# A two-layer graph network on one core: unrolled loops become hardware loops, and the wait that frees a PSUM bank moves from VectorE to TensorE

## The chip, the cores and the metric

One Trainium2 chip, one core of it. The metric is the device time of the whole kernel in microseconds (us). The kernel before takes 10904.62 us, the median of three runs (10894.75 to 10924.91).

## The reference

12,500 nodes with 256 features in fp32. 212,500 edges (100,000 in both directions and one loop per node) are sorted by their target node. Two layers follow, each a graph attention and a mixture of experts:

```python
h = (x @ W).reshape(N, HEADS, HEAD_DIM)
e = leaky_relu(a_src[src] + a_dst[dst], 0.2)
e = exp(e - segment_max(e, dst)[dst])
alpha = e / segment_sum(e, dst)[dst]
out = segment_sum(alpha[:, :, None] * h[src], dst)
```

The first attention has 4 heads and the second has 8. The first mixture has 8 experts (two hidden layers each, weighted by a softmax over all), the second picks 2 of 4 experts by scores that another small attention over 131,072 edges gives. What the change touches most is `out`: for each edge a row `h[src]` is fetched, weighted, and summed over the edges of one target.

## The kernel before, in words

Each stage is a block in which five programs, one per engine, run side by side and meet only at semaphores. SP issues direct DMAs, POOL issues indirect ones (gathers), PE is TensorE, DVE is VectorE, ACT is ScalarE. The order of work on each engine is written out by hand.

**sum_messages** (tiles named g0sm in the first layer, g1sm in the second) handles the sorted edges in 1760 tiles of 128 edges, one edge per partition. SPAN = 32 tiles are a block (`T` in the code), so there are N = 55 blocks; a block's rows lie in one of two slots `a`, and LOT = 4 tiles are a lot, the unit in which POOL, ACT and SP proceed. For tile `u` of block `k`:

- POOL `gather` (L1244) fetches 128 rows of `htab` into `slot[a][:, u, :]`. The slot must be free: the lot of block k-2 must have been summed (`summed`).
- ACT `rows_to` (L1273, L1277) builds a 0/1 matrix `to` that sends each edge of the tile to its target's row. ACT `pick` (L1291) copies the attention terms of a whole block once all 32 gathers have landed.
- DVE `message` (L1497) multiplies the row by its weight in place and signals `msg_ready`.
- PE `add_up` (L1351) multiplies `to` with the messages into PSUM bank `sump[u % 4]` and signals `summed`. An fp32 matmul shows as two MATMUL records.
- DVE `add` (L1520) adds the sum carried from tile u-1 (`now`) to that bank's contents and signals `added`. So a bank is free for tile u+4 once `added` has counted tile u.

LEAD says how many tiles `message` runs ahead of `add`: DVE's order is message(u), add(u-3), message(u+1), add(u-2), and so on. VectorE instructions wait on their own results by semaphore: add(u) reads what add(u-1) wrote, and message(u) waits for `added` up to tile u-4. The initial memset counts BANKS = 4 into `added`.

The weights of block k are computed by DVE in 15 pieces (`weigh(s)`, s = 0 to 14, short scans and transposes). They are placed one by one between the messages of the second half of block k-1 (function `both`), with `weigh(17)` after message 1 of block k. PE serves them between its own matmuls: `turn_in(k)` (two or four transposes, L1326) stands behind add_up(15) of block k-1, `turn_back(k)` (L1334, L1338) stands behind add_up(30) of block k-1, and `correct(k)` (L1344) stands behind add_up(1) of block k. DVE waits for `turn_in` in weigh(0) (L1400), ACT for `turn_back` (L1282, whose result releases message(0) of block k), and DVE for `correct` in add(0) (L1506).

SP stores every finished lot of `now` to DRAM (`keep_lots`, L1221) and loads each block's indices and marks.

**mix_experts** (f0, the first mixture) and **expert_outputs** (f1, the second) go over the nodes in 25 chunks of 512. Their PE programs are almost nothing but fp32 matmuls with 512 or 256 columns (L2249, L2296, L2551, L2569).

All loops over blocks and chunks are Python loops: each iteration's instructions stand in the program with constant semaphore counts and addresses.

Of the kernel before, what the change touches and what calls it, by code (L numbers as in the profile page):

```python
# [31 lines left out]
LOT = 4  # L32
# [3 lines left out]
class Ctx:  # L36
# [650 lines left out]
class EdgeSums:  # L687
# [113 lines left out]
    def load(self, sp, g, col, n):  # L801

        if g > 0:
# [346 lines left out]
def sum_messages(nc, K, name, tiles, H, table, lay, sums, room, beside):  # L1150
# [4 lines left out]
    LOTS, LEAD, BANKS, RING = T // LOT, 3, 4, 4  # L1155
# [5 lines left out]
    with Ctx(nc, name) as c:  # L1161
# [30 lines left out]
        with nc.Block() as block:  # L1192

            @block.sync
            def _(sp):
# [13 lines left out]
                def again(a, k, turn):  # L1209
                    sp.wait_ge(landed[a], turn * (16 * T) + 16 * T)  # L1210
                    load_src(a, k)
                    if k > 2:
# [18 lines left out]
                for i in range(N // 2 - 1):  # L1231
# [10 lines left out]
            def _(pool):  # L1242
# [18 lines left out]
                for i in range(N // 2 - 1):  # L1261
# [5 lines left out]
            def _(act):  # L1267
# [38 lines left out]
                for i in range(N // 2 - 1):  # L1306
# [15 lines left out]
            def _(pe):  # L1322
# [48 lines left out]
                for i in range(N // 2 - 1):  # L1371
# [12 lines left out]
            def _(dve):  # L1384
# [114 lines left out]
                def add(a, k, u, alone=False):  # L1499
                    before = now[:, (u - 1) % (HELD * LOT), :]  # L1500
                    if u == 0 or alone:
                        dve.wait_ge(added, k * T + u + BANKS)
# [9 lines left out]
                    if u % LOT == 0:  # L1512
                        s = u // LOT % HELD
                        if u // LOT < HELD:
                            if k > 0:
# [37 lines left out]
                for i in range(N // 2 - 1):  # L1553
# [6 lines left out]
                for u in range(T - LEAD, T):  # L1560
                    add(1, N - 2, u, True)
# [6 lines left out]
                for u in range(T - LEAD, T):  # L1568
                    add(0, N - 1, u, True)
# [527 lines left out]
def mix_experts(nc, K, name, acc, H, bias, xin, xout, beta, lifted, w, order, spare, sums):  # L2097
# [12 lines left out]
    with Ctx(nc, name) as c:  # L2110
# [25 lines left out]
        with nc.Block() as block:  # L2136

            @block.sync
            def _(sp):
# [9 lines left out]
                for i in range(0, order.chunks):  # L2149
                    load(i)  # L2150
                order.keep(sp)
                for i in range(order.chunks, NCH - 2):
# [39 lines left out]
            def _(act):  # L2192
# [34 lines left out]
                for i in range(0, NCH - 2):  # L2227
# [5 lines left out]
            def _(pe):  # L2233
# [8 lines left out]
                def arrived(q, i):  # L2242
                    if i == 0:
# [61 lines left out]
                for i in range(1, order.LOCAL):  # L2305
                    step(i, CHUNK, CHUNK)
                for j in range(0, order.PB):
                    step(j * 2 + order.LOCAL, CHUNK, CHUNK, j)
                    step(j * 2 + (order.LOCAL + 1), CHUNK, CHUNK)
                for i in range(order.chunks, NCH - 2):  # L2310
# [5 lines left out]
            def _(dve):  # L2316
# [82 lines left out]
                for i in range(at + 1, at + 3):  # L2399
# [35 lines left out]
def expert_outputs(nc, K, name, xin, z, w, edges, room):  # L2435
# [12 lines left out]
    with Ctx(nc, name) as c:  # L2448
# [14 lines left out]
        with nc.Block() as block:  # L2463

            @block.sync
            def _(sp):
# [20 lines left out]
                for g in range(0, NG - 2):  # L2487
# [13 lines left out]
            def _(act):  # L2501
# [31 lines left out]
                for g in range(0, edges.NG - 2):  # L2533
# [5 lines left out]
            def _(pe):  # L2539
# [36 lines left out]
                for i in range(0, NCH - 2):  # L2576
# [5 lines left out]
            def _(dve):  # L2582
# [37 lines left out]
                for t in range(0, NG // 2 - 1):  # L2620
# [336 lines left out]
```

## Time and profile before

| | |
|---|---|
| profiled execution, time / span | 10894.75 / 10892.6 us |
| sum_messages, first layer (600 to 3255 us) | 2655 us, 48.3 us per block |
| mix_experts, main part (3255 to 5000 us) | 1745 us |
| sum_messages, second layer (5870 to 8525 us) | 2655 us, 48.3 us per block |
| expert_outputs and the router's edges (8900 to 10560 us) | 1660 us |
| TensorE clock granted, mean over the span | 0.799 |

How to read it: a clock of 1.0 is TensorE's full 2.4 GHz, 0.5 is 1.2 GHz; a value between is a mixture of the two over the stretch. Busy times of PE are modelled, start times are recorded. A timeline row gives start, duration, engine, source line, operation, tiles, and in brackets how long the engine had been idle and what ended that.

### The profile page before, as it was taken

What the parts mean: (1) busy time and instruction counts of PE and PEld (TensorE: products, weight loads), DVE (VectorE), ACT (ScalarE), POOL (GpSimd) and SP (SyncE); (2) the same over time, 40 slices, a digit from 0 to 9 for tenths busy, and PEclk for the clock granted to TensorE, in tenths of its full rate; (3) what the DMA queues carried; (4) which work ended last, traced back from release to release, by engine and by line L of the source; (5) the groups of instructions that cost most, each with busy time, mean ns of one, the idle gap of its engine ahead of it and who ended that gap; (6) DMA issues with size and microseconds to landing.
All of it is one profiled execution on the core that took longest, in us unless ns stands there. A gap on an engine that the chain in (4) does not pass through costs nothing. (4 is left out here: it accounts for less than half of the span.)

```text
span 10892.6 us, 84556 instructions
## 1 busy us (share of the span) xinstructions
PE 7447.7 (68%) x22835; PEld 4341.2 (40%) x22835; DVE 5944.9 (55%) x16847; ACT 3449.5 (32%) x7448; POOL 5187.1 (48%) x5326
## 2 busy tenths in 40 slices
PE   1535665565659999998775665666666468888865
PEld 0422322222325555554453232332333345555544
DVE  8956666666665333333225777777777732222234
ACT  0323333333333333332223333333333432222223
POOL 0156666666641000003225666666666555556552
PEclk9767677777779999998887766677766669999987
DMA  3156665656550000001225555655655422222237
GB/s 105 58 163 188 187 189 185 188 187 187 187 177 26 24 24 24 24 25 30 16 32 184 190 187 186 191 188 186 189 186 184 147 73 55 55 53 58 55 101 230
DMA packets 665277, 1340.13 MB, mean 123 GB/s; under 512 B 202515, under 2 KB 401278, under 8 KB 664034
## 3 DMA queue, kind: packets, MB, share of 16 engines
q0 software_dynamic: 238688, 579.40, 20.7%
q1 hardware_dynamic: 399488, 729.67, 19.3%
q10 hardware_dynamic: 26626, 25.65, 0.7%
q8 instruction: 185, 3.03, 0.1%
q14 instruction: 290, 2.38, 0.1%
HBM read 710.23 MB, written 636.81 MB: 124 GB/s over the span
## 5 line engine op out<-in xcount | busy, mean ns | idle before, releaser
L1351 PE MATMUL g1sm_sump<-g_acc,g1sm_to 128*128 128x264 f32 x3520 | 1566.2, 563 | 976.5 <-DVE g_acc L1497 430.3
L1351 PE MATMUL g0sm_sump<-g_acc,g0sm_to 128*128 128x260 f32 x3520 | 1507.1, 542 | 1029.2 <-DVE g_acc L1497 444.1
L1244 POOL DMA_INDIRECT g_acc<-htab,g1sm_src x1760 | 1729.8, 983 | 920.0 <-issue 601.0
L1244 POOL DMA_INDIRECT g_acc<-htab,g0sm_src x1760 | 1712.5, 973 | 929.3 <-issue 554.3
L1497 DVE TENSOR_TENSOR g_acc<-g_acc 128x256 f32<-128x256 f32 x3520 | 1465.1, 416 | 371.2 <-remote 122.0
L1351 PEld LDWEIGHTS g1sm_sump<-g_acc,g1sm_to 128*128 128x128 f32 x3520 | 728.5, 252 | 1758.3 <-issue 1143.3
L1351 PEld LDWEIGHTS g0sm_sump<-g_acc,g0sm_to 128*128 128x128 f32 x3520 | 702.1, 244 | 1780.7 <-issue 1087.8
L797 POOL DMA_INDIRECT re_rerows<-rtab,re_resrc x1024 | 988.7, 966 | 687.5 <-PE f_yp L2569 335.8
L2381 DVE SCALAR_TENSOR_TENSOR g_acc<-f_yp,f_wgt,g_acc 128x256 f32<-128x256 f32 x784 | 342.6, 478 | 1379.1 <-PE f_yp L2296 1168.3
L1520 DVE SCALAR_TENSOR_TENSOR g_acc<-g_acc,g0sm_side,g0sm_sump 128x260 f32<-128x260 f32 x1705 | 813.6, 477 | 318.2 <-remote 138.4
L1520 DVE SCALAR_TENSOR_TENSOR g_acc<-g_acc,g1sm_side,g1sm_sump 128x264 f32<-128x264 f32 x1705 | 818.9, 480 | 179.3 <-remote 74.2
L2551 PE MATMUL f_hp<-k_arena 128*128 128x512 f32 (+1 forms) x1600 | 769.2, 633 | 199.9 <-ACT k_arena L2517 141.8
L2162 POOL DMA_DIRECT2D x<-g_acc x25 | 20.0, 799 | 1858.7 <-DVEq L2390 1694.5
L1273 ACT ACTIVATE g1sm_to<-k_iota,g1sm_side 128x128 f32<-128x128 f32 x1760 | 559.2, 388 | 862.5 <-PE g1sm_sump L1351 565.7
L2296 PE MATMUL f_yp<-k_arena 128*128 128x256 f32 x3136 | 722.2, 384 | 121.6 <-ACT k_arena L2217 111.7
L1273 ACT ACTIVATE g0sm_to<-k_iota,g0sm_side 128x128 f32<-128x128 f32 x1760 | 559.2, 388 | 776.1 <-remote 351.6
L2602 DVE TENSOR_TENSOR k_arena<-f_yp,k_arena 128x512 f32<-128x512 f32 x196 | 133.3, 690 | 1192.2 <-PE f_yp L2569 690.1
L2249 PE MATMUL f_h2p<-k_arena 128*128 128x512 f32 (+1 forms) x1600 | 735.9, 604 | 39.0 <-ACT k_arena L2217 30.0
L2569 PE MATMUL f_yp<-k_arena 128*128 128x256 f32 x3136 | 704.7, 382 | 25.0 <-issue 21.0
L2296 PEld LDWEIGHTS f_yp<-k_arena 128*128 128x128 f32 x3136 | 599.8, 192 | 284.3 <-ACT k_arena L2217 121.9
L2249 PE MATMUL f_h1p<-k_arena 128*128 128x512 f32 (+1 forms) x1600 | 710.2, 587 | 0.0
L2217 ACT ACTIVATE k_arena<-f_h2p,f_shift,f_scale 128x512 f32<-128x512 f32 (+1 forms) x400 | 307.0, 769 | 1206.1 <-PE f_h2p L2249 1031.2
(458 smaller groups left out, 9229.2 us busy)
## 6 DMA issues: line engine op xcount, KB each, us to landing
sums<-g_acc SPq DMA_DIRECT2D x440, 528.0 KB
sums<-g_acc SPq DMA_DIRECT2D x440, 520.0 KB
z<-k_arena SPq DMA_DIRECT2D x96, 512.0 KB
k_arena<-z SPq DMA_DIRECT2D x33, 1024.0 KB
g_acc<-htab,g0sm_src POOLq DMA_INDIRECT x1760
g_acc<-htab,g1sm_src POOLq DMA_INDIRECT x1760
x<-g_acc POOLq DMA_DIRECT2D x48, 512.0 KB, 3.4
re_rerows<-rtab,re_resrc POOLq DMA_INDIRECT x1024
```

The costliest lines, as they stand in the source:

```text
L797: nc.gpsimd.indirect_dma_start(self.rows[:, u, :], None, self.table, bass.IndirectOffsetOnAxis(ap=self.src[:, u:u + 1], axis=0))\
L1244: nc.gpsimd.indirect_dma_start(slot[a][:, u, :], None, table, bass.IndirectOffsetOnAxis(ap=src[a][:, u:u + 1], axis=0)).then_inc(landed[a] ...
L1273: ab = nc.scalar.activation(to[s][:, u, :], K["iota"][:, :], ACT.Abs, bias=mark[a][:, q * LOT + u:q * LOT + u + 1])
L1351: nc.tensor.matmul(sump[u % BANKS][:, 0:W], to[u // LOT % RING][:, u % LOT, :], slot[a][:, u, 0:W], start=True, stop=True).then_inc(summed, 1)
L1497: tt(m, m, slot[a][:, u, WC].unsqueeze(2).to_broadcast([P, H, D]), ALU.mult).then_inc(msg_ready, 1)
L1520: stt(out=now[:, u % (HELD * LOT), :], in0=before, scalar=keep[a][:, u:u + 1], in1=sump[u % BANKS][:, 0:W], op0=ALU.mult, op1=ALU.add).the ...
L2217: nc.scalar.activation(hs[e % 2][:, m, 0:J * P], pp[m][:, 0:J * P], ACT.Relu, bias=shift[:, l, e, m:m + 1], scale=scale[:, l, e, m:m + 1])\
L2249: mm = nc.tensor.matmul(pp[m][:, 0:J * P], ws[:, e, k, m * P:(m + 1) * P], rhs[:, k, 0:J * P], start=(k == 0), stop=(k == KC - 1))
L2296: mm = nc.tensor.matmul(yp[j // 2][:, j % 2, :], h2s[e % 2][:, k, j * P:(j + 1) * P], wos[:, e, k, :], start=(k == 0), stop=(k == KC - 1))
L2381: m = nc.vector.scalar_tensor_tensor(out=row, in0=yp[q][:, j % 2, :], scalar=wgt[:, j, e:e + 1], in1=row, op0=ALU.mult, op1=ALU.add)
L2551: mm = nc.tensor.matmul(hp[m][:, 0:J * P], w1s[:, e, k, m * P:(m + 1) * P], xT[:, k, 0:J * P], start=(k == 0), stop=(k == KC - 1))
L2569: mm = nc.tensor.matmul(yp[j // 2][:, j % 2, :], hs[e % 2][:, k, j * P:(j + 1) * P], w2s[:, e, k, :], start=(k == 0), stop=(k == HC - 1))
```

## The change

Three things are changed, none of which alters a computed value.

1. The loops over blocks and chunks become hardware loops on SP, POOL, ACT, PE and DVE. Semaphore counts and DMA addresses inside them are computed in registers from the loop's counter. The loop helper asks for a prefetch hint for the backward branch.
2. `message` no longer waits for `added`. Instead PE's `add_up` waits for it, beside `msg_ready`, and every `add` waits for its predecessor, where before only add(0) and the last ones of the two last blocks did.
3. LEAD becomes 4: DVE's order is message(u), add(u-4), message(u+1), add(u-3).

```diff
+def loop(eng, start, stop):
+    return eng.bass.Fori(start, stop, engines=(eng.engine,), hint_back_edge=True)
...
-    LOTS, LEAD, BANKS, RING = T // LOT, 3, 4, 4
+    LOTS, LEAD, BANKS, RING = T // LOT, 4, 4, 4
...
-                for i in range(N // 2 - 1):
+                with loop(sp, 0, N // 2 - 1) as i:
                     again(1, i * 2 + 3, i)
                     again(0, i * 2 + 4, i + 1)
...
                     pe.wait_ge(msg_ready, k * T + u + 1)
+                    pe.wait_ge(added, k * T + u + 1)
                     nc.tensor.matmul(sump[u % BANKS][:, 0:W], to[u // LOT % RING][:, u % LOT, :], slot[a][:, u, 0:W],
                                      start=True, stop=True).then_inc(summed, 1)
...
-                for i in range(N // 2 - 1):
+                with loop(pe, 0, N // 2 - 1) as i:
                     both(0, 1, i * 2 + 1)
                     both(1, 0, i * 2 + 2)
...
                 def message(a, k, u):
                     if u == 0:
                         dve.wait_ge(exp_ready, k + 1)
-                    dve.wait_ge(added, k * T + u - LEAD + BANKS)
...
-                def add(a, k, u, alone=False):
+                def add(a, k, u):
                     before = now[:, (u - 1) % (HELD * LOT), :]
-                    if u == 0 or alone:
-                        dve.wait_ge(added, k * T + u + BANKS)
+                    dve.wait_ge(added, k * T + u + BANKS)
```

The same replacement of `range` by `loop` is made for POOL, ACT and DVE in sum_messages, for SP, ACT, PE and two iterations of DVE in mix_experts, and for SP, ACT, PE and DVE in expert_outputs. POOL's programs outside sum_messages stay unrolled.

## Rows read from the trace of the kernel before

**Rows 1.** The page: its head, and the granted clock in 40 slices.

```profile
span 10892.6 us, 84556 instructions
PEclk9767677777779999998887766677766669999987
```

**Rows 2.** Windows by stage: us, busy of five engines, granted clock, DMA share, GB/s.

```profile
600.00:3255.00 2655.00, 1550.03 (x3850) 754.84 (x3850) 1727.36 (x5174) 909.93 (x2366) 1712.47 (x1760) 0.71 0.60 185
3255.00:5000.00 1745.00, 1707.00 (x5658) 1025.50 (x5659) 705.57 (x1499) 548.72 (x728) 157.17 (x144) 0.98 0.08 26
5870.00:8525.00 2655.00, 1632.76 (x4066) 806.95 (x4066) 1935.82 (x6037) 935.30 (x2359) 1694.55 (x1723) 0.70 0.59 185
8900.00:10560.00 1660.00, 1431.06 (x4831) 920.09 (x4831) 458.92 (x1497) 413.51 (x585) 960.65 (x995) 0.93 0.22 55
```

**Rows 3.** Groups by line: busy and mean ns of one, idle before.

```profile
L1244 POOL DMA_INDIRECT g_acc<-htab,g0sm_src x1760 | 1712.5, 973 | 929.3 <-issue 554.3 <-PE g0sm_sump L1351 219.0 <-remote 103.0
L1351 PE MATMUL g0sm_sump<-g_acc,g0sm_to 128*128 128x260 f32 x3520 | 1507.1, 542 | 1029.2 <-DVE g_acc L1497 444.1 <-issue 348.9 <-DMA sk_x<-x 172.7
L1497 DVE TENSOR_TENSOR g_acc<-g_acc 128x256 f32<-128x256 f32 x3520 | 1465.1, 416 | 371.2 <-remote 122.0 <-DVE g_acc L1520 77.0 <-issue 39.2
```

**Rows 4.** L1244 by source: who waited for the gathers (us, times).

```profile
  ACT g0sm_asrc L1291: 172.1, 33
  ACT g1sm_asrc L1291: 132.9, 21
```

**Rows 5.** Timeline of DVE, first half of a block.

```profile
1546.04 0.42 DVE L1497 TENSOR_TENSOR g_acc<-g_acc 128x256 f32<-128x256 f32 x1
1546.38 0.48 DVE L1520 SCALAR_TENSOR_TENSOR g_acc<-g_acc,g0sm_side,g0sm_sump 128x260 f32<-128x260 f32 x1
1546.89 0.42 DVE L1497 TENSOR_TENSOR g_acc<-g_acc 128x256 f32<-128x256 f32 x1
```

**Rows 6.** Timeline of DVE, second half of a block, with pieces of weigh.

```profile
1518.86 0.47 DVE L1520 SCALAR_TENSOR_TENSOR g_acc<-g_acc,g0sm_side,g0sm_sump 128x260 f32<-128x260 f32 x1
1519.25 0.47 DVE L1435 TENSOR_TENSOR_SCAN g0sm_fwd<-g0sm_ends,g0sm_cin,g0sm_fwd 128x128 f32<-128x128 f32 x1
```

**Rows 7.** Windows at a half-clock stretch of the first half of a block.

```profile
1544.90:1547.90 3.00, 3.00 (x7) 2.16 (x8) 2.86 (x8) 1.27 (x3) 2.16 (x3) 0.50 0.34 98
```

**Rows 8.** Timeline of all engines around turn_back, message(30) onward.

```profile
1528.96 0.42 DVE L1497 TENSOR_TENSOR g_acc<-g_acc 128x256 f32<-128x256 f32 x1
...
1529.30 0.48 DVE L1520 SCALAR_TENSOR_TENSOR g_acc<-g_acc,g0sm_side,g0sm_sump 128x260 f32<-128x260 f32 x1
1529.43 0.30 PEld L1351 LDWEIGHTS g0sm_sump<-g_acc,g0sm_to 128*128 128x128 f32 x2 [0.56 <-issue]
...
1529.98 0.27 PE L1334 MATMUL g0sm_backp<-k_ident,g0sm_low 128*128 128x128 f32 x1
...
1530.29 0.28 ACT L1282 ACTIVATE g_acc<-g0sm_backp 128x128 f32<-128x128 f32 x1 [8.87 <-issue]
...
1530.73 0.43 DVE L1497 TENSOR_TENSOR g_acc<-g_acc 128x256 f32<-128x256 f32 x1
```

**Rows 9.** Timelines of PE, DVE and POOL around one turn_in.

```profile
1505.58 0.38 PE L1326 MATMUL g0sm_inp<-k_ident,g0sm_asrc 128*128 128x128 f32 x2
1514.79 1.21 PE L1351 MATMUL g0sm_sump<-g_acc,g0sm_to 128*128 128x260 f32 x2 [8.82 <-DVE g_acc L1497]
...
1507.42 0.18 DVE L1396 TENSOR_SCALAR g0sm_innt<-g0sm_cont 128x32 f32<-128x32 f32 x1
1507.50 0.22 DVE L1397 TENSOR_SCALAR g0sm_inn<-g0sm_ends 128x128 f32<-128x128 f32 x1
1514.02 0.29 DVE L1400 SCALAR_TENSOR_TENSOR g0sm_fill<-g0sm_ends,g0sm_inp 128x128 f32<-128x128 f32 x1 [6.29 <-DMA sk_x<-x]
...
1514.73 0.94 POOL L1244 DMA_INDIRECT g_acc<-htab,g0sm_src  x1 [3.40 <-remote]
1515.97 0.94 POOL L1244 DMA_INDIRECT g_acc<-htab,g0sm_src  x1 [0.30 <-issue]
```

**Rows 10.** The page: queues that fetch instructions; one DMA with its time to landing.

```profile
q8 instruction: 185, 3.03, 0.1%
q14 instruction: 290, 2.38, 0.1%
...
x<-g_acc POOLq DMA_DIRECT2D x48, 512.0 KB, 3.4
```

More of the change, by code:

```diff
@@ L801, in load @@
     def load(self, sp, g, col, n):
-        if g > 0:
+        if not isinstance(g, int) or g > 0:
             sp.wait_ge(self.diff_ready, g)
@@ L1260, in _ @@
                         gather(a, u)
-                for i in range(N // 2 - 1):
+                with loop(pool, 0, N // 2 - 1) as i:
                     for r in range(2):
@@ L1305, in _ @@
                 early(0, 0, 0)
-                for i in range(N // 2 - 1):
+                with loop(act, 0, N // 2 - 1) as i:
                     pick(1, i * 2 + 1, i)
@@ L1552, in _ @@
                 early(0, 0)
-                for i in range(N // 2 - 1):
+                with loop(dve, 0, N // 2 - 1) as i:
                     both(0, 1, i * 2 + 1, i)
@@ L1568, in _ @@
                 for u in range(T - LEAD, T):
-                    add(0, N - 1, u, True)
+                    add(0, N - 1, u)
 class Sums:
@@ L2147, in load @@
                     sp.dma_start(x[:, 0:J, :], xv[:, bass.ds(i * CHUNK + CHUNK, J), :]).then_inc(x_in, 16)
-                for i in range(0, order.chunks):
+                with loop(sp, 0, order.chunks) as i:
                     load(i)
                 order.keep(sp)
-                for i in range(order.chunks, NCH - 2):
+                with loop(sp, order.chunks, NCH - 2) as i:
                     load(i)
@@ L2226, in _ @@
                 copy_xT(0)
-                for i in range(0, NCH - 2):
+                with loop(act, 0, NCH - 2) as i:
                     step(i, CHUNK, CHUNK)
@@ L2304, in _ @@
                 step(0, CHUNK, CHUNK)
-                for i in range(1, order.LOCAL):
+                with loop(pe, 1, order.LOCAL) as i:
                     step(i, CHUNK, CHUNK)
-                for j in range(0, order.PB):
+                with loop(pe, 0, order.PB) as j:
                     step(j * 2 + order.LOCAL, CHUNK, CHUNK, j)
                     step(j * 2 + (order.LOCAL + 1), CHUNK, CHUNK)
-                for i in range(order.chunks, NCH - 2):
+                with loop(pe, order.chunks, NCH - 2) as i:
                     step(i, CHUNK, CHUNK)
@@ L2398, in _ @@
                     step(i, CHUNK, CHUNK)
-                for i in range(at + 1, at + 3):
+                with loop(dve, at + 1, at + 3) as i:
                     step(i, CHUNK, CHUNK, True)
@@ L2486, in _ @@
                 edges.load(sp, 0, 0, G)
-                for g in range(0, NG - 2):
+                with loop(sp, 0, NG - 2) as g:
                     step(g + LAG, CHUNK, CHUNK, g)
@@ L2532, in _ @@
                     step(i, CHUNK, CHUNK)
-                for g in range(0, edges.NG - 2):
+                with loop(act, 0, edges.NG - 2) as g:
                     step(g + edges.LAG, CHUNK, CHUNK, g)
@@ L2575, in _ @@
                 turn(0)
-                for i in range(0, NCH - 2):
+                with loop(pe, 0, NCH - 2) as i:
                     step(i, CHUNK, CHUNK)
@@ L2619, in _ @@
                     step(i, CHUNK, CHUNK)
-                for t in range(0, NG // 2 - 1):
+                with loop(dve, 0, NG // 2 - 1) as t:
                     for half in range(2):
```

9 lines of the change are left out of this document (4 added, 5 removed).

## The prediction, made before the changed kernel was run

> **What bounds the kernel now.** I read first the windows by stage, then the groups by line, then timelines of single blocks. Half of the span, 2 x 2655 us, is sum_messages [rows 2], and there the change does most. No engine is full in it: POOL is busy 1712 of 2655 us, DVE 1727 and 1936, PE 1550 and 1633. So the stage is a ring of waits. Its period is 2655 / 55 = 48.3 us per block. Two floors lie under it. POOL needs 32 gathers of 0.973 us [rows 3] with 0.30 us between two [rows 9], 40.7 us. DVE needs 32 messages and adds at 0.85 us a pair (1546.04 to 1546.89) [rows 5], 27 us, plus the weigh pieces, and it waits for PE at three handovers per block: turn_in, turn_back, correct.
>
> The ring turns on one side or the other. In 33 of 55 blocks of the first layer and 21 of 55 of the second, ACT's pick waits for the gathers [rows 4]: in about half of the blocks POOL's chain is the later one, in the other half that of DVE and PE.
>
> One thing in the trace I can describe but not explain. At 1505.58 PE starts the last transpose of turn_in, and DVE, which waits only for it, goes on at 1514.02 [rows 9]; POOL stops for 3.4 us and PE for 8.8 us meanwhile. PE's results are reported late now and then, most where PE has nothing further to start. With 48.3 us against floors of 40.7 us these stalls are what the ring loses. The change doesn't touch their cause as far as I can see, but they are why no number below is sharp.
>
> mix_experts and expert_outputs are bound by PE: busy 1707 of 1745 us and 1431 of 1660 us [rows 2].
>
> **The change part by part.** *The wait moved off message.* Between an add and the message behind it DVE now spends 0.51 us (1546.38 to 1546.89) [rows 5], because message waits for that add's result. Behind an add that nobody waits for, the next instruction starts after 0.39 us (1518.86 to 1519.25) [rows 6]. After the change the wait stands before the next add, and a message of 0.34 us (1546.04 to 1546.38) lies between and covers it. That is 0.12 us for each step in which no weigh piece stands between add and message: the first half of each block, 16 x 110 = 1760 steps. But it pays only when PE keeps up. At half clock PE makes 7 MATMUL records in 3.00 us [rows 7], 0.43 each, 0.86 a step, and that is DVE's old pace. PE's mean clock in the two stages is 0.71 and 0.70 [rows 2], so it is at full clock (0.705 - 0.5) / 0.5 = 41% of the time: 1760 x 0.41 x 0.12 = 87 us gained. Were all steps at full clock, it would be 211 us.
>
> The Trainium skill (VectorE: DVE Perf Modes, The DRAIN you can't avoid) says that a semaphore after each VectorE instruction costs nothing over one after the last only. By that rule this part would gain 0 instead of 87 us; the rows above disagree with it by 0.12 us per step, and I go by the rows.
>
> *LEAD 4 and the wait on PE.* Before, add_up(u) starts 0.47 us after message(u) starts (1528.96 to 1529.43) [rows 8]. After, it also needs add(u-4), which DVE starts 0.34 us after message(u) and which takes 0.48 us; with the 0.05 us between message's end and PE's start that is 0.87 us, 0.40 us later. In full flow this costs nothing, as add(u) is now one step further back (covered by one more message). It is not covered where PE's next work hangs behind add_up: turn_in behind add_up(15), turn_back behind add_up(30). Around turn_back there is no slack: message(30) starts at 1528.96, ACT's exponential at 1530.29, message(0) of the next block at 1530.73 [rows 8], 1.77 us later, and DVE's own two steps would be 2 x 0.85 = 1.70. So 0.40 us is lost at each of two handovers: 2 x 110 x 0.40 = 88 us. At correct, add(0) is one message further back too, so I count nothing.
>
> *Waits as instructions, registers.* PE has a second wait per tile, and all counts come from registers. No row shows a register operation. The nearest is the pace at which DVE starts its shortest instructions, 0.08 us (1507.42 to 1507.50) [rows 9]. In flow I hide these: PE, which issues most, needs 0.08 x 8 = 0.6 us of 0.85 per step, with DVE's engine as cover; without that cover the ring would grow by up to 0.6 x 1760 x 2 = 2100 us, which I exclude because issue and execution overlap on every engine in the timelines. At a handover they stand in line: 2 x 0.08 us, three handovers, 110 blocks, 53 us, between 0 and about 106.
>
> These three go into the chain of DVE and PE: -87 + 88 + 53 = +54 us, and that chain is the later one in half of the blocks: +27 us.
>
> *POOL.* Each of 8 lots per block waits with a computed count, 0.08 us more, if the 0.30 us between gathers doesn't hide it: 8 x 110 x 0.08 = 70 us at most, 0 at least. POOL's chain is the later one in half of the blocks: 35 us.
>
> *Backward branches.* The loops of sum_messages run 26 times, 25 branches taken, in two layers: 50 per engine. Three or four instructions at 0.08 us: 50 x 0.3 = 15 us. The upper bound is a rival below.
>
> *SP* passes its stores, index loads and mark loads (15 DMAs a block) through registers; it is behind, not ahead, of the ring: stores are due four lots later. 0. *The expert stages:* PE starts 5658 + 5659 records in 1745 us [rows 2], one per 0.154 us, twice the 0.08 us, so its queue covers added operations: 5 us for all, up to 45 chunks x 40 waits x 0.08 = 144 us if nothing were covered.
>
> Sum: 27 + 35 + 15 + 5 = +82 us on the profiled execution's own 10894.75 us (span 10892.6 and 2.15 around it): 10977 us. That execution is 9.9 us below the median of the runs shown; I put the time at 10980.
>
> **The rivals.** *DVE's saving prevails (faster).* One mechanism: add_up at the handovers is late anyway, because PE's earlier results are (the stall of rows 9), so the 88 and 53 us vanish behind it, while PE restarts after each such stall at once on an add instead of after add and message, so that even half-clock steps gain. Then 1760 x 0.12 = 211 us in half of the blocks, -106: 10790. It decides if the mean handover wait in the trace is longer than 0.40 us without the new wait. For it: the stall shown. Against: the same stalls stop POOL, whose 40.7 us stay. Chance 0.25.
>
> *It cancels (no change).* Register operations stay hidden and 87 stands against 88: 10895 to 10920. For it: all terms are small and half covered. Against: nothing speaks for a handover with slack. Chance 0.20.
>
> *The branches cost a fetch (clearly slower).* Instructions arrive by DMA: 3.03 + 2.38 MB [rows 10] for 84556 instructions [rows 1], 64 B each, in order. If a taken branch has to wait for its target, the price is a DMA from issue to landing; the nearest row says 3.4 us [rows 10]. One exposed fetch per branch is 50 x 3.4 = 170 us, two engines in turn 340 us; in place of the 15 us this gives 10895 + 67 + 170 = 11132 to 11302. For it: the body of DVE's loop is two blocks long. Against: the hint, and the queue of started work in front of each engine. Chance 0.20.
>
> The Trainium skill (Runtime: NRT & Kernel Launch, Instruction fetch mechanics) states that fetching runs ahead only in order, and that a taken branch to a target outside the two pages held stalls until that page is fetched. It speaks against this change, and its time is that of this rival. No row of the kernel before shows such a branch.
>
> **How the numbers follow.** Forecast, slower by 0.3 to 1.4%: chance 0.35. Two executions tell a change of this kernel from none at about 0.3%, 33 us. Faster 0.25, same 0.20, slower 0.35 + 0.20 = 0.55. The range holds 8 in 10: from 10780 (the fast rival's price) to 11200 (the fetch rival's lower price and half of its second engine).
>
> **What would show it.** Right: DVE's pace in the first half of a block drops from 0.85 to 0.73-0.75 us at full clock and stays at 0.86 at half clock; add_up starts about 0.87 us after its message; period 48.3 to about 49 us; instruction queues move fewer packets. Wrong: the period falls below 47.5 us (fast rival), or an idle time of 2 us and more on DVE or PE appears once per two blocks at the loop's first line (fetch rival), or the pace grows beyond 0.86 us everywhere, which would mean that register operations aren't hidden. The forecast is most easily wrong in the late results of PE: if they change by 1 us per block, that alone is 110 us.

## The result and the profile after

The changed kernel takes 11096.24 us, the median of its runs (11088.75 to 11125.03), against 10904.12 us (10894.75 to 10924.91): ratio 1.0179, 95% interval 1.0162 to 1.0196, so 1.8% slower, +192 us. The forecast was 10980 us, +76 us against this median. Direction and range were right, but the size was less than half of what came. The profiled execution of after took 10998.26 us, 98 us under that median. A second timing of the same kernel (after_again, below) has a profiled execution of 11122.96 us, 17 us above its own median of 11105.64. Stage lengths below come from single profiled executions, and I read only differences that several kernels repeat.

The head of the page after, the clock in 40 slices and the queues that fetch instructions; they answer to [rows 1, 10]:

```profile
span 10996.5 us, 109454 instructions
...
PEclk9756677776769999998886767767667579899987
...
q8 instruction: 50, 0.82, 0.0%
q14 instruction: 102, 0.84, 0.0%
```

There are 24900 more instructions, all of them register and branch operations and separate waits. But the queues that fetch them move 1.66 MB instead of 5.41.

Windows of after by stage, the same stretches as in [rows 2]:

```profile
600.00:3255.00 2655.00, 1507.26 (x3817) 801.92 (x3818) 1628.54 (x5145) 907.07 (x2361) 1759.30 (x1760) 0.70 0.59 184
3255.00:5000.00 1745.00, 1701.52 (x5621) 1019.06 (x5620) 715.49 (x1526) 544.46 (x723) 157.49 (x144) 0.98 0.08 27
5870.00:8525.00 2655.00, 1528.65 (x3962) 795.80 (x3962) 1816.54 (x5902) 919.35 (x2318) 1751.84 (x1735) 0.70 0.58 182
8900.00:10560.00 1660.00, 1372.89 (x4624) 881.89 (x4624) 434.08 (x1366) 394.18 (x552) 952.47 (x985) 0.90 0.21 51
```

mix_experts (second line) is as before; sum_messages (first and third) gets less done in the same stretch; and expert_outputs (last) shows the largest change in clock and in finished matmuls: 4624 PE records instead of 4831, clock 0.90 instead of 0.93. By first and last instruction expert_outputs grew from 1697 us (8847 to 10544) to 1760 us (8897 to 10657); the two sum_messages stages grew by 12 and 37 us. (The second runs from 5821 to 8525 us in before, 2704 us or 49.2 per block; the window of [rows 2] leaves out its first 49 us.) In the profiled execution of after_again the same three stages grew by 99, 47 and 74 us, so what the fast execution of after lacks of the +192 us lies in these stages too.

Groups by line of after, answering to [rows 3]; L1523 is the add:

```profile
L1248 POOL DMA_INDIRECT g_acc<-htab,g0sm_src x1760 | 1759.3, 1000 | 897.8 <-issue 507.9 <-PE g0sm_sump L1356 175.2 <-remote 162.5
L1356 PE MATMUL g0sm_sump<-g_acc,g0sm_to 128*128 128x260 f32 x3520 | 1480.8, 547 | 1074.3 <-issue 514.9 <-DVE g_acc L1523 306.6 <-remote 143.8
L1501 DVE TENSOR_TENSOR g_acc<-g_acc 128x256 f32<-128x256 f32 x3520 | 1437.8, 409 | 119.0 <-ACT g_acc L1286 70.0 <-issue 49.0
L1523 DVE SCALAR_TENSOR_TENSOR g_acc<-g_acc,g0sm_side,g0sm_sump 128x260 f32<-128x260 f32 x1705 | 813.3, 477 | 652.2 <-remote 418.0 <-PE g0sm_sump L1356 112.4 <-issue 111.6
```

The wait has moved as the diff says: the message's idle time fell from 371.2 to 119.0 us, and the add of the first layer now waits 652.2 us, where before it waited 318.2:

```profile
L1520 DVE SCALAR_TENSOR_TENSOR g_acc<-g_acc,g0sm_side,g0sm_sump 128x260 f32<-128x260 f32 x1705 | 813.6, 477 | 318.2 <-remote 138.4 <-PE g0sm_sump L1351 125.7 <-issue 53.6
```

Of the forecast's signs, the faster pace is there in part and the later add_up in full. A timeline of DVE in the first half of a block (message, add, message), answering to [rows 5]:

```profile
1700.41 0.41 DVE L1501 TENSOR_TENSOR g_acc<-g_acc 128x256 f32<-128x256 f32 x1
...
1700.74 0.48 DVE L1523 SCALAR_TENSOR_TENSOR g_acc<-g_acc,g0sm_side,g0sm_sump 128x260 f32<-128x260 f32 x1
...
1701.14 0.42 DVE L1501 TENSOR_TENSOR g_acc<-g_acc 128x256 f32<-128x256 f32 x1
```

That is a pace of 0.73 us, where it was 0.85; 1183 of the 3520 steps run at 0.72 to 0.74. But 467 of these start while the granted clock is 0.5, and there the forecast had the pace stay at 0.86; only 46 steps in all still take 0.84 to 0.87 us, where 1499 did before.

The last message before turn_in with the weight load of its add_up, answering to [rows 8]:

```profile
1704.07 0.42 DVE L1501 TENSOR_TENSOR g_acc<-g_acc 128x256 f32<-128x256 f32 x1
...
1704.99 0.30 PEld L1356 LDWEIGHTS g0sm_sump<-g_acc,g0sm_to 128*128 128x128 f32 x2 [0.43 <-issue]
```

That is 0.92 us, where the forecast had 0.87.

### The profile page after: what moved, and what is told of

Its sections match the earlier page's. It is cut to its first block and busy times, and to the rows that moved or that the text cites. A ratio compares the mean times of both kernels' runs of the same rounds, so it can differ in the third digit from the quotient of the medians.

```text
span 10996.5 us, 109454 instructions
## 1 busy us (share of the span) xinstructions
PE 7338.9 (67%) x22835; PEld 4403.3 (40%) x22835; DVE 5790.1 (53%) x16847; ACT 3448.4 (31%) x7448; POOL 5285.4 (48%) x5326
## 5 line engine op out<-in xcount | busy, mean ns | idle before, releaser
L1356 PE MATMUL g1sm_sump<-g_acc,g1sm_to 128*128 128x264 f32 x3520 | 1496.5, 544 | 1081.4 <-issue 365.8
L1248 POOL DMA_INDIRECT g_acc<-htab,g1sm_src x1760 | 1775.7, 1009 | 916.5 <-issue 511.2
L1356 PE MATMUL g0sm_sump<-g_acc,g0sm_to 128*128 128x260 f32 x3520 | 1480.8, 547 | 1074.3 <-issue 514.9
L1248 POOL DMA_INDIRECT g_acc<-htab,g0sm_src x1760 | 1759.3, 1000 | 897.8 <-issue 507.9
L1501 DVE TENSOR_TENSOR g_acc<-g_acc 128x256 f32<-128x256 f32 x3520 | 1437.8, 409 | 119.0 <-ACT g_acc L1286 70.0
L1356 PEld LDWEIGHTS g0sm_sump<-g_acc,g0sm_to 128*128 128x128 f32 x3520 | 758.2, 255 | 1744.2 <-issue 1323.6
L1523 DVE SCALAR_TENSOR_TENSOR g_acc<-g_acc,g0sm_side,g0sm_sump 128x260 f32<-128x260 f32 x1705 | 813.3, 477 | 652.2 <-remote 418.0
L2384 DVE SCALAR_TENSOR_TENSOR g_acc<-f_yp,f_wgt,g_acc 128x256 f32<-128x256 f32 (+1 forms) x784 | 342.7, 479 | 1379.6 <-PE f_yp L2299 1195.3
L1523 DVE SCALAR_TENSOR_TENSOR g_acc<-g_acc,g1sm_side,g1sm_sump 128x264 f32<-128x264 f32 x1705 | 818.9, 480 | 391.6 <-remote 224.8
```

Of the source, the lines that this page charges most:

```text
L1248: nc.gpsimd.indirect_dma_start(slot[a][:, u, :], None, table, bass.IndirectOffsetOnAxis(ap=src[a][:, u:u + 1], axis=0)).then_inc(landed[a] ...
L1501: tt(m, m, slot[a][:, u, WC].unsqueeze(2).to_broadcast([P, H, D]), ALU.mult).then_inc(msg_ready, 1)
L1523: stt(out=now[:, u % (HELD * LOT), :], in0=before, scalar=keep[a][:, u:u + 1], in1=sump[u % BANKS][:, 0:W], op0=ALU.mult, op1=ALU.add).the ...
L2384: m = nc.vector.scalar_tensor_tensor(out=row, in0=yp[q][:, j % 2, :], scalar=wgt[:, j, e:e + 1], in1=row, op0=ALU.mult, op1=ALU.add)
```

## The experiments

Theories at the start: the forecast's terms (all small, spread over sum_messages); the loops cost everything; the waits cost everything.

**The change in two halves.** waits_only keeps the moved wait, LEAD 4 and PE's wait, with every loop written out. loops_only is the reverse. Where an experiment writes a loop out, its edit is, for each such line:

```
-                with loop(dve, 0, N // 2 - 1) as i:
+                for i in range(0, N // 2 - 1):
```

and where it has the old waits, the edit is, with the other lines of the diff on added put back as they were:

```
-    LOTS, LEAD, BANKS, RING = T // LOT, 4, 4, 4
+    LOTS, LEAD, BANKS, RING = T // LOT, 3, 4, 4
...
-                    pe.wait_ge(added, k * T + u + 1)
...
+                    dve.wait_ge(added, k * T + u - LEAD + BANKS)
                     m = slot[a][:, u, 0:DIM].rearrange("p (h d) -> p h d", h=H)
```

> Changed kernel with every loop written out again: LEAD 4, the self-wait on add_up's own step and PE's extra wait on added stay, no register and no branch. By the forecast's terms -87 us (self-wait off the message) + 44 us (half of the 88 us of later handovers) = -43 us, 10861 us against 10904 (ratio 0.996). Rival W (the later order is what costs: the chain of sums ends one step later at every handover in every block, in both directions and with PE's late results on top): +50 to +150 us, ratio 1.005 to 1.014. Rival L (all of the +192 us is the loops'): -87 to 0 us, ratio 0.992 to 1.000, and the loops alone would then cost as much as or more than the whole change.

> Kernel before with all loops of the change, but its own waits and LEAD 3. By the forecast's terms +27 us (registers at the handovers) + 35 us (POOL's waits) + 15 us (branches) + 5 us (expert stages) = +82 us, 10986 us (ratio 1.0075). Rival L: the loops cost the whole +192 us or more (up to +280 us if the waits save 87): ratio 1.018 to 1.026. Rival W: the loops are nearly free, ratio 1.000 to 1.005.

> Kernel before with the loops of sum_messages alone (two stages of 55 blocks), its own waits, expert stages written out. By the forecast's terms 27 + 35 + 15 = +77 us, 10981 us (ratio 1.007). Rival E (loops cost where the expert stages run): 0 to +30 us. Rival L: the part of the +192 us and more that isn't the expert stages', +100 to +200 us (ratio 1.009 to 1.018).

> Kernel before with the loops of mix_experts and expert_outputs alone, its own waits, sum_messages written out. By the forecast +5 us, 10909 us (ratio 1.0005), since PE's and ACT's waits would cover the registers. Rival E: expert_outputs, whose span grew by 63 us in the profiled execution of the changed kernel while mix_experts grew by 1 us, is where a good third of the price is: +60 to +110 us (ratio 1.0055 to 1.010).

Measured on one chip, the kernel before at 10796.54 us:

| kernel | median us | ratio (95%) | us |
|---|---|---|---|
| waits_only | 10759.90 | 0.9958 (0.9939 to 0.9978) | -45 |
| loops_only | 11104.95 | 1.0284 (1.0259 to 1.0309) | +307 |
| loops_sum | 10959.38 | 1.0144 (1.0121 to 1.0168) | +155 |
| loops_exp | 10947.69 | 1.0130 (1.0106 to 1.0153) | +140 |

(us is the ratio less one, times 10796.54.) The waits are a gain. The loops cost 2.8%, almost equally in the two places, and 155 + 140 is 295 of 307. In the expert stages +5 us had been expected. By their traces mix_experts grew by 8 us over waits_only (2412 to 2420), and expert_outputs by 136 (1632 to 1768).

The chip matters too. The kernel before takes 10797 us on this one and took 10904 us in the first timing, and expert_outputs, whose code waits_only leaves as it was, takes 1632 us here and 1697 us there. Where effects from different chips are added or multiplied below, a gap of some tenths of a percent may be the chips'.

**Where both engines stand still.** One chunk of expert_outputs in loops_exp, a timeline of all engines (in brackets the idle time before). PE's 16 records at L2555 are the four hidden matmul groups of expert 0. The activations at L2521 take their results, and the next expert's matmuls wait for the activations:

```profile
9575.97 7.03 PE L2555 MATMUL f_hp<-k_arena 128*128 128x512 f32 x16
...
9576.76 0.94 POOL L801 DMA_INDIRECT re_rerows<-rtab,re_resrc  x1 [0.30 <-issue]
...
9583.01 0.94 POOL L801 DMA_INDIRECT re_rerows<-rtab,re_resrc  x1 [0.30 <-issue]
...
9592.42 0.95 POOL L801 DMA_INDIRECT re_rerows<-rtab,re_resrc  x1 [0.30 <-issue]
9593.44 0.69 ACT L2521 ACTIVATE k_arena<-f_hp,k_f1b1s 128x512 f32<-128x512 f32 x1 [23.55 <-issue]
9593.67 0.95 POOL L801 DMA_INDIRECT re_rerows<-rtab,re_resrc  x1 [0.30 <-issue]
...
9594.18 3.78 PE L2555 MATMUL f_hp<-k_arena 128*128 128x512 f32 x4 [11.19 <-ACT k_arena L2521]
...
9597.71 2.42 ACT L2521 ACTIVATE k_arena<-f_hp,k_f1b1s 128x512 f32<-128x512 f32 x4 [3.58 <-DMA htab<-g1nt_rows]
```

PE's work of this step ends at 9583.00, and the first activation that needs it starts at 9593.44. From 9583.00 to 9593.44 neither PE nor ACT does anything. What does run is POOL: 21 gathers in a row since 9568.00, all but one of them 1.25 us apart, the last over at 9594.62. The other activations come 3.1 us after that. This is the "late result" of [rows 9], long enough here to be seen whole. As a measure I take the time from the first hidden matmul of a chunk to its first activation, which would be 1.9 us if nothing were late. It is read from the start times of the two in each chunk's timeline. Its median over 25 chunks is 8.1 us in before, 6.8 in waits_only and 16.7 in loops_exp (16.8 in after).

So there were two new theories: Registers, that the extra register instructions cost by themselves on some engine (PEreg and Chain are its forms for PE and for DVE), or Hold, that the loops lengthen this hold of PE's results (called Phase, Stream or Hold in what was expected).

**One engine's loops at a time.**

> Kernel before with one kind of loop: PE's in mix_experts and expert_outputs; all other engines' code written out, its own waits. The loops of these two functions on all engines cost 1.3 % (+141 us) in the first batch, nearly all of it in expert_outputs. Theory PEreg (PE's extra register instructions and its branch back are what costs): +100 us or more, ratio 1.009 to 1.014. Theory Phase (an engine that feeds PE, DVE or ACT, gets a few tenths of a microsecond later at its handovers and POOL's stream of gathers then runs without a pause, during which PE's results come late): at most +30 us, ratio up to 1.003. The forecast: 0.

> Kernel before with the loops of DVE and ACT in mix_experts and expert_outputs alone; PE's and SP's code written out. Theory PEreg: at most +30 us, ratio up to 1.003. Theory Phase: most of the +141 us, ratio 1.008 to 1.013. The forecast: +2 us.

> Kernel before with one kind of loop: PE's in sum_messages, in both stages; all other engines' code written out. All loops of sum_messages together cost 1.44 % (+157 us) in the first batch. Theory PEreg: +100 us or more, ratio 1.009 to 1.014. Theory Chain (the registers ahead of DVE's waits, twice for each handover, are what costs, since DVE carries the chain of sums): at most +40 us, ratio up to 1.004. The forecast's terms for PE alone: 110 blocks x 2 handovers x 0.08 us = +18 us, halved +9 us, and 50 branches +15 us: +24 us.

> Kernel before with one kind of loop: DVE's in sum_messages, in both stages; all other engines' code written out. All loops there cost +157 us, PE's alone +47 us. Theory Chain (DVE carries the chain of sums, 2 stages x 55 blocks x 64 waits by register): +60 to +110 us, ratio 1.0055 to 1.010. By the forecast's terms 110 blocks x 4 waits x 0.08 us = +35 us halved, and branches: about +25 us, ratio 1.002.

> Kernel before with one kind of loop: POOL's in sum_messages; all other engines' code written out. By the forecast's terms 110 blocks x 8 waits x 0.04 us = +35 us where POOL is the bound, ratio 1.003. Theory Chain: POOL's waits end later than the chain needs in few blocks, 0 to +15 us.

> Kernel before with the loops of ACT and SP in sum_messages alone. All loops there cost +157 us; PE's alone +47, DVE's +13, POOL's +29. Theory Additive: the rest, +68 us, ratio 1.006. Theory Hold (each engine that comes to a handover late lengthens the same hold of PE's results, and several together do so more than their sum): +10 to +35 us, ratio 1.001 to 1.003. The forecast: 0 for SP and ACT.

| loops of | in | ratio (95%) | first activation, us |
|---|---|---|---|
| PE | expert stages | 1.0035 (1.0024 to 1.0046) | 11.5 |
| DVE, ACT | expert stages | 1.0050 (1.0033 to 1.0066) | 10.9 |
| PE | sum_messages | 1.0043 (1.0029 to 1.0057) | |
| DVE | sum_messages | 1.0012 (1.0000 to 1.0024) | |
| POOL | sum_messages | 1.0027 (1.0016 to 1.0037) | |
| ACT, SP | sum_messages | 1.0046 (1.0030 to 1.0062) | |

No engine is the culprit. In sum_messages the parts add up to 1.28% of the 1.44%, so within the intervals they may simply add up. ACT and SP, forecast at 0, have a third of it; their 1.0046 lies between the 1.001 to 1.003 of Hold and the 1.006 of Additive. In the expert stages 0.85 of 1.30%, the rest being SP's (not run alone), or from their meeting, or the chips', since the parts ran where the kernel before takes 10908 us. PEreg and Chain both fall: neither PE alone nor DVE alone costs most. Phase misses its figures as well: it had DVE and ACT at 1.008 to 1.013, and they cost 1.0050.

**Without the gathers.** The edit, and the same for the gathers of expert_outputs:

```
-                    nc.gpsimd.indirect_dma_start(
-                        slot[a][:, u, :], None, table,
-                        bass.IndirectOffsetOnAxis(ap=src[a][:, u:u + 1], axis=0)).then_inc(landed[a], 16)
+                    nc.gpsimd.memset(slot[a][:, u, :], 0.0).then_inc(landed[a], 16)
```

> Kernel before with every gather of rows in sum_messages (3520) and expert_outputs (1048) replaced by a POOL memset of the tile that it would fill, with the same semaphore: no row is gathered, so the output is not the reference's. It is the base for the same kernel with loops. Theory Stream (PE's results are late because POOL's gathers run): no late results, the first gelu of a chunk starts right behind its matmul (5.9 us late on average in the kernel before), expert_outputs 1550 to 1600 us instead of 1697, both sum_messages stages shorter. Theory None (late for another reason): lateness and stages of the same size as before.

> The kernel with all loops and the waits of before, with the same memsets in place of the gathers. With gathers the loops cost 2.84 % (+308 us: about +100 in expert_outputs, +145 in the two stages of sum_messages). Theory Stream: in expert_outputs the cost goes with the gathers, below +20 us there, since the loops act by a longer hold of PE's results (first gelu of a chunk 13.9 us late instead of 5.9). Theory Registers (register instructions in front of waits cost by themselves, at the handovers): the same +80 to +110 us in expert_outputs and +120 to +150 us in sum_messages without gathers.

nog_plain takes 9011.51 us, nog_loops 9020.20 us, with the kernel before at 10797.32 us on the same chip. The loops, worth 307 us with gathers, cost 9 us without them. The window over the whole of expert_outputs in nog_plain:

```profile
7283.00:8666.00 1383.00, 1375.74 (x4932) 921.75 (x4932) 460.55 (x1474) 428.35 (x596) 68.86 (x1025) 1.00 0.17 57
```

The same of nog_loops:

```profile
7287.00:8670.00 1383.00, 1375.73 (x4930) 922.19 (x4931) 460.46 (x1474) 428.34 (x596) 68.61 (x1025) 0.99 0.17 56
```

And of after, which has its gathers:

```profile
8897.00:10657.00 1760.00, 1455.86 (x4932) 942.32 (x4932) 465.29 (x1473) 421.57 (x596) 993.08 (x1025) 0.90 0.21 51
```

PE is full, 1376 of 1383 us, in both: its register operations cost a full PE nothing. The stages of sum_messages are 1763 and 2022 us in nog_plain, 1769 and 2026 in nog_loops, with DVE busy 1685 of 1763 us in the first; so DVE's registers too are covered to within 10 us. What these two kernels can't show is the price where an engine isn't full and its register operations stand in line at a handover; the pair with pauses at the end bears on that. Even in before, the gathers cost 314 us of expert_outputs' 1697.

**The gather or its bytes.**

```
-                    nc.gpsimd.indirect_dma_start(
-                        slot[a][:, u, :], None, table,
-                        bass.IndirectOffsetOnAxis(ap=src[a][:, u:u + 1], axis=0)).then_inc(landed[a], 16)
+                    pool.dma_start(slot[a][:, u, :], table[u * P:u * P + P, :]).then_inc(landed[a], 16)
```

> Kernel before with every gather of rows in sum_messages and expert_outputs replaced by a plain DMA issued by POOL that loads 128 fixed rows of the same table into the same tile: the same bytes in rows of the same length, but no indirect addresses; the output is not the reference's. Theory Descriptors (PE's results are held while POOL itself works through a gather): late results vanish as they did with memsets, first gelu of a chunk 0 to 1 us late, expert_outputs about 1390 to 1450 us. Theory Bytes (the transfers of the rows hold them up): late results stay, first gelu some 4 to 6 us late and expert_outputs 1600 us or more.

9051.47 us against 10905.02, ratio 0.8302 (with memsets 0.8338, on another chip). A timeline of one chunk of expert_outputs; POOL's DMA_DIRECT2D stand where gathers stood:

```profile
7778.55 7.89 PE L2551 MATMUL f_hp<-k_arena 128*128 128x512 f32 x18
7779.01 2.65 POOL L801 DMA_DIRECT2D re_rerows<-rtab  x5 [0.28 <-PE f_yp L2569]
7779.52 0.36 SPq L2476 DMA_DIRECT2D z<-k_arena  x1
7780.46 0.69 ACT L2517 ACTIVATE k_arena<-f_hp,k_f1b1s 128x512 f32<-128x512 f32 x1 [7.99 <-PE f_hp L2551]
```

From 7778.55 to 7780.46 are 1.9 us, so nothing is late in that chunk, nor in 23 of the 24 others (the first reads 3.8). The bytes are the same, and DMA moved 276 and 243 GB/s in the two stages of sum_messages instead of 185. What holds PE's results is the indirect gather on POOL, not the amount of data. Two other things changed with it, and nothing separates them: the rows lie one behind the other in the table, and POOL is busy 0.53 us with such a DMA instead of 0.94.

**Pauses between gathers.** First a short one:

```
+                pool.wait_ge(self.padded, u)
+                nc.gpsimd.memset(self.pad[:, :], 0.0).then_inc(self.padded, 1)
```

> Kernel before with one POOL memset of a spare 128x64 tile behind each of the 1048 gathers of expert_outputs, each gather waiting for the memset before it: some 0.2 to 0.4 us more between two gathers, as in the traces no other work of POOL runs in this stage. In the trace of the kernel with loops, PE's results of a chunk were handed on only 3 us after POOL's run of 20 gathers in a row had ended, while PE and ACT both stood idle. Theory Stream (PE's results are held up while gathers follow one another at 1.25 us): with pauses the results come on time, ACT's and PE's idle time in expert_outputs shrinks, ratio 0.990 to 0.997, as long as POOL keeps up (1048 gathers of 1.6 us are 1680 us against a stage of some 1640 us, so POOL may itself become the bound: then up to +50 us, but with fewer late results in the trace). Theory None (the late results have nothing to do with the gathers' spacing): 0 to +50 us and as many late results as before.

Ratio 0.9975 (0.9960 to 0.9991). The memset vanished in the 0.30 us that lie between gathers anyway: the spacing went from 1.25 to 1.28 us, and the first activation stayed late (8.7 us). This settled nothing, so a longer one went behind every fourth gather:

```
+                if u % 4 == 0:
+                    pool.wait_ge(self.padded, u // 4)
+                    nc.gpsimd.memset(self.pad[:, :], 0.0).then_inc(self.padded, 1)
```

> Kernel before with a POOL memset of a spare 128x768 tile behind every fourth gather of expert_outputs, by the trace's 321 ns for a memset of 264 elements some 0.8 us: runs of at most four gathers between pauses of 1.1 us, where now half of the gathers are in runs of 10 and more. The shorter pause of a 64-element memset per gather (spacing 1.25 to 1.28 us) left the first gelu of a chunk as late as before (6.2 us against 5.9) and gave a ratio of 0.9975. Theory Stream with trickle (results come through in each pause): first gelu under 3 us late, ratio 0.990 to 0.997. Theory Share (each gather costs PE's results a fixed share of time, spaced or not): lateness and stage as before, ratio 0.998 to 1.003.

10760.61 us against 10905.02: ratio 0.9870 (0.9854 to 0.9886), 141 us faster by work that does nothing, and better than expected. One chunk of it, all engines:

```profile
9511.48 0.95 POOL L802 DMA_INDIRECT re_rerows<-rtab,re_resrc  x1 [0.30 <-issue]
9512.12 13.90 PE L2559 MATMUL f_hp<-k_arena 128*128 128x512 f32 x32
9512.43 0.76 POOL L807 MEMSET re_repad<- 128x768 f32 x1
9513.35 1.50 POOL L802 DMA_INDIRECT re_rerows<-rtab,re_resrc  x1 [0.16 <-issue]
9514.04 0.69 ACT L2525 ACTIVATE k_arena<-f_hp,k_f1b1s 128x512 f32<-128x512 f32 x1 [10.67 <-issue]
```

and the window over the whole of its expert_outputs:

```profile
8862.00:10406.00 1544.00, 1437.55 (x4932) 940.55 (x4932) 491.45 (x1474) 433.48 (x596) 1187.95 (x1281) 0.97 0.24 59
```

The first activation comes after 1.9 us in this chunk and in the median one, and the stage takes 1544 us instead of 1697. The hold isn't gone everywhere: in 8 of the 25 chunks the first activation still takes more than 2.5 us, at most 20.5. The same gathers, 1.25 us apart within each four, do no harm of that size once a 0.76 us memset stands between the fours.

**The whole once more, and both kernels with pauses.**

> The changed kernel once more, against the kernel before on another chip, since its parts were timed on other chips than the whole: loops alone 1.0284, waits alone 0.9958, product 1.0241, whole 1.0179 in its first timing. Theory Additive: ratio 1.022 to 1.026. Theory Cover (the later add_up of the new waits takes up part of what the loops make late): 1.016 to 1.020 again.

11105.64 us against 10905.02, ratio 1.0184 (1.0169 to 1.0199): the +1.8% repeats, and the halves don't multiply (1.0284 x 0.9958 = 1.0241). With loops, the waits are worth 1.0184 / 1.0284, 1.0% instead of 0.4%, if that isn't the chips': whole and halves were timed on different ones.

> All code written out, the new waits (ratio 0.9958 alone), the memset of 128x768 behind every fourth gather of expert_outputs (ratio 0.987 alone), and as a new part a POOL memset of a spare 128x512 tile behind each lot of four gathers in sum_messages: by 321 ns for 264 elements and 757 ns for 768 some 0.53 us, so that POOL needs about 1760 x 1.25 + 440 x 0.4 = 2376 us for a stage that takes 2650 us. Without the new part 0.9958 x 0.987 = 0.983. Theory Stream: pauses let the chain's results through in sum_messages too, 50 to 300 us less in each of its two stages, ratio 0.93 to 0.975. Theory Already paused (POOL waits there at the head of a lot anyway, so the pause only takes the place of a wait): stages within 20 us of before, ratio 0.981 to 0.986. Theory Bound (POOL's later gathers are what the messages wait for): stages longer, ratio 0.985 to 1.00.

> The changed kernel, loops and waits, with the same memsets in expert_outputs and sum_messages as the kernel written out. Theory Hold (the loops' price is more of PE's late results): with the pauses the loops cost far less than the 1.8 to 2.8 % that they cost without them: expert_outputs within 25 us of the kernel written out (without pauses 100 us more), first gelu of a chunk under 4 us late where it was 13.7 to 16.6 us late, and the whole within 0.8 % of it. Theory Registers: the loops go on costing 250 to 300 us, 2.3 to 2.8 % over the kernel written out.

The part that both have and the others lack is this, in sum_messages:

```
                     for u in range(LOT):
                         gather(r, q * LOT + u)
+                    nc.gpsimd.memset(pad[:, :], 0.0).then_inc(padded, 1)
```

| kernel | median us | ratio (95%) | expert_outputs | sum_messages |
|---|---|---|---|---|
| best (written out) | 11024.31 | 1.0190 (1.0173 to 1.0207) | 1549 | 2820, 2817 |
| after_paused (loops) | 11061.49 | 1.0214 (1.0198 to 1.0230) | 1548 | 2841, 2835 |

The name was too hopeful: with pauses in sum_messages the kernel is slower than before. What DVE waited for in the first layer of best (us, times, longest):

```profile
DVE g0sm_fill L1413 <- PE g0sm_inp L1338: 1100.5, 54, 22.1
...
DVE g_acc L1531 <- remote: 16.5, 8, 4.1
```

The adds, which sat idle for 652.2 us in after and 464.4 in waits_only, wait 20 us, and fill never starts more than 0.04 us after PE's transposes end. But now DVE stands at fill once per block for 20 us, the end of a chain of gathers, ACT's copy and turn_in. Who waited for the gathers in best (us, times), to be set against [rows 4]:

```profile
  ACT g0sm_asrc L1303: 1378.8, 55
  ACT g1sm_asrc L1303: 1061.0, 54
```

The copy waits for the gathers in every block, where it did in half of them before. The late results are gone and POOL's chain is the later one: the mechanism of theory Bound, though the ratio, 1.0190, lies above the 0.985 to 1.00 that it gave. In expert_outputs POOL had room (989.7 of 1697 us busy before); in sum_messages it had not.

What after_paused tells is the comparison of the two: in expert_outputs loops cost 136 us without pauses and nothing with them (1548 against 1549), the first activation is at 1.9 us in the median chunk of both (over 2.5 us in 7 of the 25 chunks with loops, in 12 without), and the whole is 37 us, 0.34%, apart. Without pauses, loops on top of the new waits cost 1.0184 / 0.9958, 2.3%. PE isn't full in these two stages (1428 of 1549 and 1438 of 1548 us), so register operations at the handovers are cheap too. For expert_outputs theory Hold stands.

For sum_messages it stands only in part. There the pauses make POOL the bound, which by itself could hide what loops cost. And the late results can be summed directly, counting for each fill and add on DVE the time from the end of PE's matmul or of DVE's own instruction before it, whichever is later, where it is over 0.2 us. In loops_exp, whose sum_messages is written out, that is 357 us at fill and 406 at the adds of both stages; in loops_sum, on the same chip, 612 and 196. The wait at turn_in grows by 255 us, that at the adds shrinks by 210, and the stages grow by 142. With memsets in place of the gathers the sum is 6 us. So the price needs the gathers, but that it is all hold isn't shown here.

## Why the prediction was wrong in size

**The sum.** It comes to 10977 us on an execution that lies 9.9 us below the median, so 10987 and not 10980; this changes nothing below.

**The waits (sum of -87 and +88, halved: about 0).** Measured alone -45 us. Both mechanisms are in the trace (pace 0.73 us; add_up 0.92 us behind its message). For the experiment I had taken -87 whole and 88 halved, which gives -43; that it lies next to -45 is in part luck. The condition "only at full clock" failed: the forecast had 41% of 1760, 722 steps, gain 0.12 us, and in waits_only 1276 run at 0.72 to 0.74 us, 367 of them begun at a granted clock of 0.5. That is 153 us of gain, of which 45 arrive; what takes the rest is not separated into the later handovers and the half of the blocks in which POOL's chain is the later one. Together with loops the waits seem to be worth more, some 106 us (11105 x 0.0097).

The Trainium skill (VectorE: DVE Perf Modes, The DRAIN you can't avoid) would have had 0 for the gain. The pace of 0.73 instead of 0.85 us disagrees with it by 0.12 us a step, and waits_only, which has that gain and the later handovers, is faster.

**Registers in sum_messages (+27), POOL's waits (+35), branches (+15).** Together +77; measured +155 (loops_sum). By engine the terms don't hold either: DVE's loops, which carry the chain, cost 0.12%, ACT's and SP's, put at 0, 0.46%. As register and branch operations by themselves these terms are small: 9 us for the whole kernel without gathers, 37 with gathers and pauses.

**The expert stages (+5).** This is the step that failed by most: +140 us (loops_exp). The cover that I named ("its queue covers added operations") is real, since PE is full and no slower when nothing is gathered. What I left out is what the same operations do to PE's late results, and that a stage with gathers alongside isn't bound by PE, though PE is busy in 86% of it.

**The late results.** I described them, called them what the ring loses, and wrote that the change doesn't touch their cause; I also wrote that 1 us a block of them would be 110 us. That sentence was the bigger term. The cause is POOL's run of gathers, and in expert_outputs the change makes the hold longer (first activation at 6.8 us in waits_only, 16.7 in loops_exp), though by what path stays open. I could have read it from the rows I had: mix_experts, a stage with 88 gathers, has PE at 1707 of 1745 us, expert_outputs, the same kind of work beside about a thousand, 1431 of 1660 [rows 2].

**The rivals.** *A fetch per branch* (11132 to 11302 us) lies next to the measured time, and is refuted: the fetching queues moved less, not more, between 740 and 3179 us of after no instruction was fetched at all, and the loops, with all their branches, cost 9 us when nothing was gathered. The Trainium skill (Runtime: NRT & Kernel Launch, Instruction fetch mechanics) makes a taken branch stall when its target isn't in the two pages held; at 9 us for all branches and registers of the kernel, no such stall shows. The longest body in sum_messages, DVE's, is 345 recorded instructions. *DVE's saving prevails* holds in direction for the waits alone (0.9958), at less than half of its 106 us.

**Open.** By what path a few register operations make the hold longer, and how much of the +155 us in sum_messages is the hold. Each engine's loops add their part, and in the looped kernels the results come out in one burst behind POOL's run instead of one by one during it (activations 1 to 4 of a chunk start on average 5.9, 5.8, 3.8 and 0.9 us after both their matmul and the activation ahead of them in before, 13.9, 3.6, 0 and 0 us in loops_exp); I have no run that separates a shift in time against the gathers from anything else. Nor can the records tell whether PE's results are there and only their semaphores late, or PE itself later than its modelled ends. A kernel with the new waits and the pause in expert_outputs alone (0.9958 x 0.987 = 0.983, if the two multiply) wasn't run; the fastest one that was is pause_long.

## What to carry to other kernels

When PE and its consumer both stand idle in a trace and POOL is in a long run of indirect gathers, suspect the gathers, whatever the busy shares say, and test it with memsets or plain DMAs in their place. Price a small edit on any engine by what it does to that stall, and not by its own instructions alone. Where POOL has slack, a pause behind every few gathers is worth trying; where POOL is nearly full, the same pause makes it the bound. And a loop instead of written-out code was nearly free here only where no such stall was near.

## What the hardware showed that I had not expected

- While POOL issued indirect gathers 1.25 us apart, results of PE reached ACT up to 19 us and DVE up to 17 us after the matmul's recorded end (loops_exp). With plain DMAs from POOL (same bytes) or memsets in their place: 0 of 25 chunks late past the first, expert_outputs 1383 instead of 1697 us, and the kernel 17% faster.
- A 0.76 us memset on POOL behind every fourth gather takes the lateness of the median chunk to zero, not that of every chunk (8 of 25 stay late); a pause that lengthens the spacing only from 1.25 to 1.28 us doesn't.
- Some 21000 register and branch operations more (105710 instructions in nog_loops, 84728 in nog_plain) cost 9 us (0.1%) where no gathers ran, on engines that were 96 and 99% busy (DVE in the first sum_messages, PE in expert_outputs).
- Loops cut the instructions fetched from 5.41 to 1.66 MB without any gain in time that could be seen.
